# A graph kernel's merge products: routes in fixed registers, loaded after the products of the group before

## The diff under test

PE gets a fixed set of registers for one group of steps, one set for each layer. They are loaded for group 0 at the start, and for group i + 1 right after the last product of group i; the table has an extra first row of zeros for the load past the last group. The number of rows (in attend: of scored quads) that a group waits for lies in the same table row. The products copy a register (`snap`) where they use it. The loop's bound on PE and VectorE is likewise held in a fixed register, loaded at the start and then after each block's loop for the block that follows. ScalarE's loop in attend is as before. Of the set-up of the tables only the layout is shown.

```diff
+    FIELDS = (1 + SPAN, 2 + 3 * SPAN)
+    def next_route(self, te, i):
+        lo, hi = self.FIELDS
+        j = self.within(i * -1 + SLICES, SLICES, "a group of steps or the one past the last")
+        te.reg_load(self.route, self.c["routes"][0:1, bass.ds(j, 1), lo:hi].rearrange("p j k -> p (j k)"))
+        te.reg_alu(self.needed, self.rows_wanted, 1, ALU.max)
+    def registers(self, te):
+        lo, hi = self.FIELDS
+        name = self.ph.nc.make_name(f"{self.ph.name}_route")
+        self.route = [te.alloc_register(f"{name}_{k}") for k in range(hi - lo)]
+        self.needed = te.alloc_register(f"{name}_needed")
+        self.ins, self.outs, self.rows_wanted = self.route[0:SPAN], self.route[SPAN:2 * SPAN], self.route[2 * SPAN]
+    def places_of(self, te, k):
+        return (self.within(te.snap(self.ins[k]), (RING - 1) * D, "a count modulo the ring, times 128"),
+                self.within(te.snap(self.outs[k]), (4 * Q - 1) * P, "a count modulo 16, times 128"))
     def products(self, te, i):
-        j = i * -1 + (SLICES - 1)
-        if not isinstance(i, int):
-            j = te.snap(j)
-        far = te.value_load(self.c["far"][0:1, bass.ds(j, 1)], min_val=1, max_val=ET - 1)
-        _, offsets = self.ph.nc.values_load_multi_w_load_instructions(
-            self.c["routes"][0:1, bass.ds(j, 1), 0:2, :].rearrange("p j k h -> p (j k h)"),
-            engines=[mybir.EngineType.PE], min_val=0, max_val=(RING - 1) * D,
-            skip_runtime_bounds_check_because="a count modulo the ring, times 128")
-        outs = [self.ph.nc.s_assert_within(v, 0, (4 * Q - 1) * P, skip_runtime_bounds_check_because=
-                "a count modulo 16, times 128") for v in offsets[SPAN:]]
-        te.wait_ge(self.rows_done, far)
+        te.wait_ge(self.rows_done, te.snap(self.needed))
         for half in range(2):
             te.wait_ge(self.pick_done, i * 2 + (half + 1))
             for h in range(SPAN // 2):
                 k = half * (SPAN // 2) + h
-                last = te.matmul(self.sums[:, bass.ds(outs[k], P)], self.pick[:, k], self.ring[:, bass.ds(offsets[k], D)],
+                row, out = self.places_of(te, k)
+                last = te.matmul(self.sums[:, bass.ds(out, P)], self.pick[:, k], self.ring[:, bass.ds(row, D)],
                                  start=False, stop=False, skip_group_check=True)
             last.then_inc(self.half_done, 1)
+        self.next_route(te, i + 1)
     def clear(self, te, g):
         return te.matmul(self.bank(g), self.c["blank"][:, GROUP:GROUP + P],
@@ -1456,18 +1480,23 @@
     def paced(self, eng, work):
         count = eng.alloc_register(f"{self.ph.name}_{self.ph.nc.make_name('slices')}")
+        pace = eng.alloc_register(f"{self.ph.name}_{self.ph.nc.make_name('pace')}")
         eng.reg_mov(count, 1)
+        eng.reg_load(pace, self.c["pace"][0:1, 0:1])
         def until(g):
-            pace = eng.value_load(self.c["pace"][0:1, bass.ds(g.n, 1)], min_val=1, max_val=SLICES)
-            with eng.While(lambda: eng.snap(count) < pace):
+            with eng.While(lambda: eng.snap(count) < eng.snap(pace)):
                 work(eng, eng.snap(count))
                 eng.reg_add(count, count, 1)
+            eng.reg_load(pace, self.c["pace"][0:1, bass.ds(g.n + 1, 1)])
         return until
 
...
+        self.registers(te)
+        self.next_route(te, 0)
         self.products(te, 0)
         return self.paced(te, self.products)
...
+    FIELDS = (0, 1 + 3 * SPAN)
+    def registers(self, te):
+        super().registers(te)
+        self.rows_wanted, self.tiles_of = self.route[0], self.route[1:1 + SPAN]
+        self.ins, self.outs = self.route[1 + SPAN:1 + 2 * SPAN], self.route[1 + 2 * SPAN:1 + 3 * SPAN]
     def products(self, te, i):
-        j = i * -1 + (SLICES - 1)
-        if not isinstance(i, int):
-            j = te.snap(j)
-        wanted = self.quads_wanted(te, i)
-        _, offsets = self.ph.nc.values_load_multi_w_load_instructions(
-            self.c["routes"][0:1, bass.ds(j, 1), :, :].rearrange("p j k h -> p (j k h)"),
-            engines=[mybir.EngineType.PE], min_val=0, max_val=(RING - 1) * D,
-            skip_runtime_bounds_check_because="a count modulo the ring, times 128")
-        outs = [self.ph.nc.s_assert_within(v, 0, (4 * Q - 1) * P, skip_runtime_bounds_check_because=
-                "a count modulo 16, times 128") for v in offsets[SPAN:2 * SPAN]]
-        tiles_of = [self.ph.nc.s_assert_within(v, 0, ET - 1, skip_runtime_bounds_check_because=
-                    "the number of a node tile") for v in offsets[2 * SPAN:]]
-        te.wait_ge(self.quad_done, wanted)
+        te.wait_ge(self.quad_done, te.snap(self.needed))
         for half in range(2):
             te.wait_ge(self.pick_done, i * 2 + (half + 1))
             for h in range(SPAN // 2):
                 k = half * (SPAN // 2) + h
-
-                te.matmul(self.degrees[:, bass.ds(tiles_of[k], 1)], self.pick[:, k].bitcast(BF16)[:, 1::2],
+                row, out = self.places_of(te, k)
+                tile = self.within(te.snap(self.tiles_of[k]), ET - 1, "the number of a node tile")
+                te.matmul(self.degrees[:, bass.ds(tile, 1)], self.pick[:, k].bitcast(BF16)[:, 1::2],
                           self.c["one"][:, :], start=False, stop=False, skip_group_check=True)
-                last = te.matmul(self.sums[:, bass.ds(outs[k], P)], self.pick[:, k],
-                                 self.ring[:, bass.ds(offsets[k] * 2, D)],
+                last = te.matmul(self.sums[:, bass.ds(out, P)], self.pick[:, k], self.ring[:, bass.ds(row * 2, D)],
                                  start=False, stop=False, skip_group_check=True)
             last.then_inc(self.half_done, 1)
+        self.next_route(te, i + 1)
 
...
-        c["routes"] = ph.sb("routes", [1, SLICES, 3, SPAN], I32)
-        c["far"] = ph.sb("far", [1, SLICES], I32)
-        c["pace"] = ph.sb("pace", [1, SLICES], I32)
+        c["routes"] = ph.sb("routes", [1, 1 + SLICES, 2 + 3 * SPAN], I32)
+        c["pace"] = ph.sb("pace", [1, SLICES + 1], I32)
```

More of the change, by code:

```diff
@@ L1183, in _ @@
             sp.wait_ge(stored, 64)
-            for k, kind in enumerate((0, 1, 3)):
-                sp.dma_start(c["routes"][0:1, :, k, :], s["rtab"][kind:kind + 1, 0:SLICES * SPAN]
+            for k, kind in enumerate((3, 0, 1)):
+                sp.dma_start(c["routes"][0:1, 1:, 1 + k * SPAN:1 + (k + 1) * SPAN],
+                             s["rtab"][kind:kind + 1, 0:SLICES * SPAN]
                              .rearrange("k (j h) -> k j h", h=SPAN)).then_inc(rows_in, 16)
@@ L1262, in _ @@
             dve.tensor_copy(n8f[:, :], n8[:, :]).then_inc(n8_done, 1)
-            dve.tensor_scalar(c["far"][:, :], t8[:, :], -1.0, float(ET - 1), ALU.mult, ALU.add)
+            dve.memset(c["routes"][:, 0, :], 0)
+            dve.tensor_scalar(c["routes"][:, 1:, 1 + 3 * SPAN], t8[:, :], -1.0, float(ET - 1), ALU.mult, ALU.add)
             dve.drain()
@@ L1268, in _ @@
             dve.memset(c["quads"][:, 0:QUAD_LEAD], EG)
+            dve.memset(c["pace"][:, SLICES:], SLICES)
+            dve.drain()
+            dve.tensor_copy(c["routes"][:, 1:, 0], c["quads"][:, QUAD_LEAD:])
             dve.wait_ge(n8_spread, 1)
@@ L1275, in _ @@
             dve.wait_ge(need_turned, 1)
-            dve.tensor_copy(c["pace"][:, ::-1], pN[0:1, P:P + SLICES])
+            dve.tensor_copy(c["pace"][:, SLICES - 1::-1], pN[0:1, P:P + SLICES])
             dve.wait_ge(turned, 1)
@@ L1408, in picks @@
         if not isinstance(i, int):
-            column = dve.snap(column)
+            column = self.within(dve.snap(column), (SLICES - 1) * SPAN, "the first step of a group")
         half_span = SPAN // 2
@@ L1429, in picks, with within @@
             last.then_inc(self.pick_done, 1)
-    def products(self, te, i):
-        j = i * -1 + (SLICES - 1)
-        if not isinstance(i, int):
-            j = te.snap(j)
-        far = te.value_load(self.c["far"][0:1, bass.ds(j, 1)], min_val=1, max_val=ET - 1)
-        _, offsets = self.ph.nc.values_load_multi_w_load_instructions(
-            self.c["routes"][0:1, bass.ds(j, 1), 0:2, :].rearrange("p j k h -> p (j k h)"),
-            engines=[mybir.EngineType.PE], min_val=0, max_val=(RING - 1) * D,
-            skip_runtime_bounds_check_because="a count modulo the ring, times 128")
-        outs = [self.ph.nc.s_assert_within(v, 0, (4 * Q - 1) * P, skip_runtime_bounds_check_because=
-                "a count modulo 16, times 128") for v in offsets[SPAN:]]
-        te.wait_ge(self.rows_done, far)
+    def within(self, value, most, why):
+        return self.ph.nc.s_assert_within(value, 0, most, skip_runtime_bounds_check_because=why)
+    FIELDS = (1 + SPAN, 2 + 3 * SPAN)
[13 more added lines that the diff above has]
+                self.within(te.snap(self.outs[k]), (4 * Q - 1) * P, "a count modulo 16, times 128"))
+    def products(self, te, i):
+        te.wait_ge(self.rows_done, te.snap(self.needed))
         for half in range(2):
```

(10 more changed lines are left out.)

## The computation

```python
row, col = edge_index[0], edge_index[1]            # layer 0, "attend"
h_src = h[row]
ew = sigmoid(relu(concat([h_src, h[col]], 1) @ We1 + be1) @ We2 + be2)[:, 0]
aggr = segment_sum(ew[:, None] * h_src, col, n)
gate = sigmoid(concat([h, aggr], -1) @ Wg + bg)
out = ln(gate * aggr + (1.0 - gate) * h)
...
agg = segment_sum(x[src] * edge_weight[:, None], dst, n) / maximum(deg, 1.0)[:, None]   # layer 1, "weigh"
out = x + alpha * (agg @ W.T + b)
...
agg = segment_sum(x[src], dst, n) / maximum(deg, 1.0)[:, None]     # layer 2, twice: "norm", then "close"
out = agg @ Wl + x @ Wr + b
...
msg = einsum('nd,rdo->rno', x, weight)[edge_type, src]             # layer 3, "relate"
out = relu(segment_sum(msg, dst, n) + x @ self_loop_weight + bias)
```

## Where the time went without the edit

| what | us |
|---|---|
| median of 3 runs | 6085.69 (6077.25 to 6088.47) |
| the profiled execution, its time | 6089.38 |
| its span in the trace | 6087.6 |
| PE busy with matmuls in the span | 4415.5 (73%) |
| VectorE busy | 3533.5 (58%) |
| ScalarE busy | 2390.3 (39%) |
| GpSimd busy | 3267.6 (54%) |
| attend, from the first to the last clear of its sums | 628.5 to 2266.4 |
| weigh, the same | 2339.6 to 3126.9 |
| norm, the same | 3151.8 to 4159.2 |
| close, the same | 4195.1 to 4861.7 |

### One profiled run, no edit

How to read it: one execution, slowest core, us unless ns; L and a number is a source line. 1 busy time by engine, 2 the same in 40 slices (tenths; PEclk the granted TensorE clock), 3 DMA queues, 4 the chain that set the end, 5 groups by cost and what they waited for, 6 DMA issues and landing times. The chain is left out here.

```text
span 6087.6 us, 109319 instructions
## 1 busy us (share of the span) xinstructions
PE 4415.5 (73%) x20702; PEld 3143.9 (52%) x20703; DVE 3533.5 (58%) x11545; ACT 2390.3 (39%) x5908; POOL 3267.6 (54%) x3294
## 2 busy tenths in 40 slices
PE   1998577666677654555659999996555569888887
PEld 1888344444444433554547777765444535444444
DVE  4997256666655646666653333333555567777776
ACT  1999234444444423443323333331111134333333
POOL 3776523333456754433554232453545677777776
PEclk9999677776766656778889999997666689999998
DMA  4997323333334424444445444443545334444334
GB/s 87 324 329 285 107 69 109 105 104 108 112 115 124 124 80 129 136 128 123 131 122 140 124 127 126 131 128 81 129 113 120 95 87 127 118 117 114 110 107 102
DMA packets 905461, 782.72 MB, mean 129 GB/s; under 512 B 86768, under 2 KB 755469, under 8 KB 905070
## 3 DMA queue, kind: packets, MB, share of 16 engines
q1 hardware_dynamic: 795038, 568.31, 31.4%
q0 software_dynamic: 95200, 197.12, 12.3%
q10 hardware_dynamic: 14832, 13.51, 1.1%
HBM read 430.30 MB, written 359.82 MB: 130 GB/s over the span
## 5 line engine op out<-in xcount | busy, mean ns | idle before, releaser
L1526 POOL DMA_INDIRECT attend_side<-t_nodeq,const_qidx x392 | 400.4, 1021 | 697.5 <-DVE attend_z L1550 595.3
L875 PE MATMUL relate_pm<-relate_mk,const_Wrel 128*128 128x512 f32 x1616 | 762.3, 627 | 0.0
L1395 POOL DMA_INDIRECT norm_ring<-t_h,const_gidx x391 | 391.1, 1000 | 627.8 <-PE norm_sums L1448 459.3
L1395 POOL DMA_INDIRECT weigh_ring<-t_h,const_gidx x391 | 380.8, 974 | 481.8 <-PE weigh_sums L1448 271.3
L738 POOL DMA_INDIRECT relate_got<-t_state,relate_gi x416 | 496.0, 1192 | 152.4 <-issue 124.4
L781 DVE SCALAR_TENSOR_TENSOR relate_mk<-relate_marks,relate_ehT 128x512 f32<-128x512 uint8 x808 | 499.4, 685 | 121.7 <-ACT relate_ehT L838 108.3
L1395 POOL DMA_INDIRECT close_ring<-t_mix,const_gidx x391 | 387.7, 992 | 338.8 <-PE close_sums L1448 152.7
L1448 PE MATMUL close_sums<-close_ring,close_pick 128*128 x1568 | 329.6, 395 | 276.2 <-DVE close_pick L1426 209.0
L1636 PE MATMUL attend_sums<-attend_ring,attend_pick 128*128 x1568 | 515.2, 491 | 0.0
L875 PEld LDWEIGHTS relate_pm<-relate_mk,const_Wrel 128*128 128x128 f32 x1616 | 320.7, 204 | 371.2 <-issue 301.0
L750 POOL DMA_INDIRECT t_sums<-relate_row,relate_si x392 | 441.2, 1125 | 126.6 <-issue 118.8
(11 more groups left out here) (295 smaller groups left out, 10206.6 us busy)
## 6 DMA issues: line engine op xcount, KB each, us to landing
t_node<-enter_hp SPq DMA_DIRECT2D x97, 512.0 KB
t_state<-close_xo SPq DMA_DIRECT2D x97, 260.0 KB
relate_x<-t_state SPq DMA_DIRECT2D x97, 260.0 KB
t_sums<-const_zeros SPq DMA_DIRECT2D x97, 258.0 KB
relate_ag<-t_sums SPq DMA_DIRECT2D x97, 258.0 KB
enter_x<-in_x_dram SPq DMA_DIRECT2D x97, 256.0 KB
t_xb<-enter_xb SPq DMA_DIRECT2D x97, 256.0 KB, 3.3
t_nodeq<-enter_hq SPq DMA_DIRECT2D x97, 256.0 KB
```

The lines of the kernel that those rows point to most:

```text
L875: te.matmul(self.pm[g.half % len(self.pm)][:, :], self.c["Wrel"][:, r, :], self.mk[:, r % self.MK], start=r == 0, stop=r == self.R - 1).th ...
L1395: pl.indirect_dma_start(out=self.ring[:, (t % RING) * D:(t % RING + 1) * D], out_offset=None, in_=self.table[:, :], in_offset=bass.Indirec ...
L1526: pl.indirect_dma_start(out=self.side[:, t % (Q * self.SIDE) * D:(t % (Q * self.SIDE) + 1) * D], out_offset=None, in_=self.side_table[:, : ...
```

## A guess before measuring

The prediction saw PE, VectorE, ScalarE and the gathers handing work round, an engine's sequencer time counting only where it holds up others. 6086 less 110 (attend) and 35 (weigh, close) gave 5940 us, between 5820 and 6050.

## Timing with the edit

Slower: a run takes 15.8% more time than it did.

The kernel after took 7048.89 us (median of 4 runs, 7043.61 to 7053.61), the kernel before 6087.08 us in the same comparison: a ratio of 1.1579, 95% interval 1.1563 to 1.1595. It is 962 us slower.

The account below looks back on a forecast made before the run.

Parts of the forecast that it names:

- 3.5 us a group in attend: Attend: PE stood 251.4 us before groups' first products, 72 times, taken for the loads of some 25 registers.
- the sum: Whole kernel: 6086 less 110 us in attend and 35 us in weigh and close, so 5940 us.
- the way to slower: Loads uncovered behind products, ahead of ScalarE's clear; with copies 0.1 us for each of 392 groups: 6125 us; slower 0.06.
- Norm was to give nothing: Norm: PE is busy 981.46 us in 1010, so no gain was counted.
- The clock: Granted 0.68 in attend's later part, 0.99 in norm; denser products could raise it; nothing counted.
- the 110 forecast: Attend: half the issue wait hidden under queued matmuls, 125 us; 110 after some returns to VectorE's and the gathers' waits.
- 35 forecast for both: Weigh and close: earlier pace load saves perhaps 0.3 us a sparse block, 45 us; the gathers leave 35.
- may cost a little: Before each product: the registers are copied once more; no size of its own given.

## Looking back

### Why the prediction was wrong

The prediction was 5940 us, in a range of 5820 to 6050, and 0.87 for faster. The kernel took 7049 us.

**The main cause.** The change does not only move PE's register loads, it lays out their table anew, and from the new layout a load takes far longer: in attend PE stood idle some 7.2 us behind a load from an odd multiple of 8 bytes and 2.8 us behind one from a multiple of 16, within the same kernel. A row grew from 96 to 104 bytes and three layers read it from byte 36 on, so that their loads begin at odd multiples of 4 bytes, and attend's by turns at a multiple of 16 and at an odd multiple of 8; before, every such load began at a multiple of 32. With the same change, but rows of 112 bytes and starts at multiples of 16 bytes, the kernel took 5812 us instead of 7049. The kernel before with nothing new but rows of 104 bytes read from bytes 36 and 4 on took 7160 us instead of 6087. So the layout makes the kernel slow with the change and without it, and the change without that layout is faster.

**The step that failed: a load costs after the change what it cost before.** The prediction took 3.5 us a group in attend, almost nothing in weigh and close and nothing in norm, from the waits of the kernel before, and asked only how much of it hides behind the products. The diff shows the new row, but neither the sum nor the way to slower had a term for it: the load itself was left as it was. Ahead of attend's products the median gap at issue was 3.8 us in the kernel before (72 gaps, 251.4 us) and 7.9 us when only the rows' layout was altered (94 gaps, 744.5 us). The way to slower priced loads that are not covered at 0.1 us a group, 39 us in all; PE's idle time behind the products was 1347 us over the 392 groups, 3.4 us each, and even with aligned rows, in a kernel that was faster on balance, 463 us, 1.2 each.

**Norm was to give nothing, as PE is busy all through it.** It gives nothing indeed with aligned rows (1020 us against 1007). But a layer in which PE never pauses is also the one in which a stall on PE counts in full: norm lost 579 us, the most of all. Of these, 351 us are idle time of PE at issue and 241 are slower matmuls (some 13 us come back elsewhere).

**The clock.** The prediction gave it nothing, or a gain. It added 241 us to the loss in norm: after a gap of 3.9 us two products took 1.91 us instead of 1.02, at a granted clock of 0.50, the lower of its two levels (1.2 and 2.4 GHz), and the granted clock of the layer was 0.82 where it had been 0.99. With aligned rows it was a gain after all: attend's granted clock rose from 0.69 to 0.77, and its matmul time fell from 1093 to 1026 us for as many matmuls.

**The direction would have been right with aligned rows, but not for the reasons given.** The gain was then 277 us where 145 were forecast. Attend gave 123, and that this is near the 110 forecast is luck: half of its 251 us of idle time at issue was to be hidden, but ahead of the products and behind them together it fell only from 258 to 230 us, and 67 us came with the higher clock. Weigh and close gave 115 and 50 us (35 forecast for both): their waits for picks fell from 478 to 186 us, and 219 us of idle time appeared behind the products. The forecast's 35 us were for an earlier load of the pace; with the slow rows and the routes' loads ahead of the products, moving that load alone made weigh and close 35 us shorter, attend 34 shorter and norm 16 longer, in one trace each. With rows of 96 bytes, and as many loads for each group as before, the changed kernel took 5846 us, 244 less than the kernel before; so the smaller number of loads accounts for little of the gain. What the new place gives apart from the fixed registers was not separated.

**Place and copies.** The way to slower that was named, loads not covered behind the products, cost time on balance only with slow loads: with the new row the kernel took 7049 us with the loads behind the products, and 6507 ahead of them. An extra aligned load of 16 registers in weigh, norm and close cost 220 us behind the products and 249 us ahead of them, in one run each, too close to rank. The copies, which "may cost a little", cost 28 us.

### What to carry to other kernels

When a change repacks a table that an engine loads into registers, check at which byte each load begins, for every row: pad the row to a multiple of 16 bytes, and start the fields that are loaded at such a multiple; here rows of 112 bytes instead of 104, read from byte 32 instead of 36, were worth 1237 us. Before a wait is moved by an estimate from the old trace, ask whether the operation that is moved is still the same operation. A layer without idle time on its engine, as norm here, has little to gain from such a move and much to lose.

### What the runs showed of the hardware

- The cost of a register load on PE depends on where it begins, here counted from the start of its table in SBUF. For loads of 16 to 26 registers, starts at odd multiples of 8 bytes left median gaps of 7.2 us in attend, against 2.8 for multiples of 16, and every kernel that began them at odd multiples of 4 bytes was slow. Multiples of 32 were no better than the other multiples of 16 (2.8 us for both), and in norm starts at 4 and at 12 bytes past a multiple of 16 left the same gap (3.8 us). Loads of one register begin at any word in all kernels here. What in the load goes slower was not shown.
- The 7.2 and 2.8 us in attend stand behind loads of 25 registers and a pace: some 0.17 us more for each register, an estimate. The Trainium skill, "Runtime: NRT & Kernel Launch", section "Instruction fetch mechanics", gives about 200 ns a register even for a bulk load; it speaks of loads from HBM. The difference between slow and aligned starts alone comes near that figure, so it cannot hold for both here; the trace does not show the whole of either. By the page an extra load of 16 registers would be 3.2 us, an estimate; the aligned one made the kernel longer by 0.75 us for each group (220 us over 294), with an unknown part of it hidden.
- Idle time on PE is paid twice where the granted clock falls after it: in norm, 3.9 us of it lengthened a block by 7.1 us, from 10.0 to 17.1, with the granted clock at 0.50 for some 6 us behind it. With the loads put back ahead of the products norm had as many gaps at issue (86) but only 110 us of them, and its granted clock was 0.96.
